# The first half block of the first layer's second product loaded during the counting

## What was changed

The load of half block 0 leaves `sync_blocks` and becomes a function of its own, which SyncE calls in the counting's loop after it has issued the stores of strip 16. By then it has waited until the 13 strips that the half block holds are stored. The slots are renumbered: half block h goes into slot (h + 2) % 3, so half block 0 takes the last slot, which no one-hot uses. The general path loads the half block again at its end.

```diff
+        def block_slot(h):
+            return blocks[:, (h + 2) % 3, :, :]
...
+        FIRST_HALF_AT = 16
...
                 e.dma_start(dstside_dram[s], strips[:, 2 + s % 2, :]).then_inc(s_dst_stored[s % 2], 16)
+                if s == FIRST_HALF_AT:
+                    for b in range(2):
+                        e.wait_ge(s_dst_stored[b], 16 * ((HALVES[0][1] + 1 - b) // 2))
+                    e.wait_ge(s_words_stored, 32)
+                    first_half_block(e, s_block[0])
             unless_covered(e, general_sync)
...
+        def first_half_block(e, loaded):
+
+            s0, s1 = HALVES[0]
+            e.dma_start(block_slot(0)[:, 0:s1 - s0, 0:BLOCKS[0][1] * P],
+                        dstside_dram.rearrange("s p n -> p s n")[:, s0:s1, 0:BLOCKS[0][1] * P]).then_inc(loaded, 16)
...
                     h = (layer * NB + bi) * 2 + hi
+                    if h == 0:
+                        continue
                     if layer == 0:
...
-                    e.dma_start(blocks[:, h % 3, 0:s1 - s0, 0:bn * P],
+                    e.dma_start(block_slot(h)[:, 0:s1 - s0, 0:bn * P],
...
-... blocks[0:SROWS, h % 3, s - s0, k * P:(k + 1) * P] ...
+... block_slot(h)[0:SROWS, s - s0, k * P:(k + 1) * P] ...
```

More of the change, by code:

```diff
@@ L345, in gnn_moe_kernel @@
                 clock += by
+        g_at["again"] = clock
+        clock += 16
         G_END = clock
@@ L372, in general_sync @@
                 e.dma_start(dstside_dram[s, 0:SROWS, :], g_dst_side).then_inc(s_general, 16)
+            e.wait_ge(s_general, g_at["again"])
+            first_half_block(e, s_general)
             e.wait_ge(s_general, G_END)
@@ L998, in tensor_nodes @@
                             for at, n in ((0, D + 1), (LOW, D)):
-                                ins = e.matmul(ps[:, node_bank(b0 + k), 0:n], blocks[0:SROWS, h % 3, s - s0, k * P:(k + 1) * P], ef[0:SROWS, s, at:at + n],
+                                ins = e.matmul(ps[:, node_bank(b0 + k), 0:n], block_slot(h)[0:SROWS, s - s0, k * P:(k + 1) * P], ef[0:SROWS, s, at:at + n],
                                                start=s == 0 and at == 0, stop=s == NS - 1 and at == LOW, skip_group_check=True)
@@ L1018, in tensor_second_product @@
                                 ins = e.matmul(ps[:, 2 * (n % 2) + fb, 0:w], ef[0:SROWS, s, part * LOW + fb * P:part * LOW + (fb + 1) * P],
-                                               blocks[0:SROWS, h % 3, s - s0, 0:w], start=s == 0 and part == 0, stop=s == NS - 1 and part == 1)
+                                               block_slot(h)[0:SROWS, s - s0, 0:w], start=s == 0 and part == 0, stop=s == NS - 1 and part == 1)
                                 if fb == FB - 1 and part == 1 and s == s1 - 1:
```

## The program it belongs to

```python
def _hypergraph_conv(x, hei, W, b, num_nodes, num_edges):
    src, he = hei[0], hei[1]
    xw = x @ W.T
    ones = jnp.ones((hei.shape[1],), x.dtype)
    deg_n = segment_sum(ones, src); deg_e = segment_sum(ones, he)
    edge_feat = b_inv[:, None] * segment_sum(xw[src], he)
    out = d_inv[:, None] * segment_sum(edge_feat[he], src)
    return out + b
```

## Where the time went without the edit

| what | value |
| --- | --- |
| time, median of 3 | 1094.64 us (1093.5 to 1095.98) |
| the profiled execution's own time | 1094.05 us |
| its span | 1092.2 us |
| TensorE busy, share of the span | 960.2 us, 88% |
| VectorE, ScalarE busy | 637.7 us, 394.9 us |
| TensorE, second product of the first layer (L999) | 1250 matmuls, 140.7 us busy, 7.4 us idle before them |
| counting, TensorE busy from 200 to 300 us | 99.03 us |
| stores of the turned counts, issued at | 241.38, 251.49, 261.60 us, ... |
| a load of a first half block (L547) | 1664 KB, median 9.9 us from issue to landing |

### One profiled run, no edit

How to read it: one execution, slowest core, us unless ns; L and a number is a source line. 1 busy time by engine, 2 the same in 40 slices (tenths; PEclk the granted TensorE clock), 3 DMA queues, 4 the chain that set the end, 5 groups by cost and what they waited for, 6 DMA issues and landing times. The chain is left out here.

```text
span 1092.2 us, 21993 instructions
## 1 busy us (share of the span) xinstructions
PE 960.2 (88%) x8293; PEld 757.7 (69%) x8293; DVE 637.7 (58%) x1705; ACT 394.9 (36%) x705; POOL 250.1 (23%) x296
## 2 busy tenths in 40 slices
PE   4788999999997999999999999999982599999930
PEld 1667898898896888878888755555661377777720
DVE  8776778778870565460000014567678577776736
ACT  6576778877761011110000013223332133333310
POOL 2200000000000111110000002445556466565510
PEclk9799999999998999999999999999885799999975
DMA  8643655654446778664444635455533122222256
GB/s 277 202 168 140 224 206 210 231 211 187 174 179 222 252 256 274 232 257 149 149 151 151 214 121 197 150 164 189 177 122 113 47 83 84 80 84 84 76 164 212
DMA packets 95894, 187.46 MB, mean 172 GB/s; under 512 B 6946, under 2 KB 70946, under 8 KB 95530
## 3 DMA queue, kind: packets, MB, share of 16 engines
q1 hardware_dynamic: 73850, 125.37, 32.6%
q0 software_dynamic: 18272, 56.14, 15.4%
q10 hardware_dynamic: 3664, 4.47, 1.3%
HBM read 109.07 MB, written 76.88 MB: 170 GB/s over the span
## 5 line engine op out<-in xcount | busy, mean ns | idle before, releaser
L973 PE MATMUL ps<-region 128*128 128x257 f16 x1250 | 165.2, 273 | 0.0
L999 PE MATMUL ps<-ef,blocks 125*128 125x257 f16 x1250 | 140.7, 274 | 7.4 <-DMA blocks<-counts_dst_side 7.4
L1018 PE MATMUL ps<-blocks,ef 125*128 125x512 f16 (+2 forms) x700 | 142.5, 365 | 1.1 <-DVE ef L1407 1.1
L936 PE MATMUL ps<-region 128*128 128x256 f16 x1250 | 140.1, 274 | 2.0 <-issue 2.0
L999 PEld LDWEIGHTS ps<-ef,blocks 125*128 125x128 f16 x1250 | 122.5, 98 | 25.6 <-issue 7.6
L936 PEld LDWEIGHTS ps<-region 128*128 128x128 f16 x1250 | 122.8, 98 | 19.3 <-issue 2.2
L973 PEld LDWEIGHTS ps<-region 128*128 128x128 f16 x1250 | 115.1, 98 | 12.1
L678 ACT ACTIVATE region<-ps 128x500 f16<-128x500 f32 (+1 forms) x175 | 95.6, 546 | 63.0 <-PE ps L907 61.2
L1018 PEld LDWEIGHTS ps<-blocks,ef 125*128 125x128 f16 x700 | 69.6, 101 | 68.8 <-issue 4.3
L1237 DVE TENSOR_TENSOR blocks<-edge_cols,iota_h 128x1024 f16<-128x1024 f16 (+1 forms) x175 | 109.3, 625 | 0.0
L907 PE MATMUL ps<-blocks 128*128 128x125 f16 x1250 | 101.4, 220 | 8.8 <-DVE blocks L1237 6.5
(11 more groups left out here) (251 smaller groups left out, 1236.3 us busy)
## 6 DMA issues: line engine op xcount, KB each, us to landing
ounts_src_side_then_rows<-region SPq DMA_DIRECT2D x25, 800.0 KB, 4.5
counts_dst_side<-region SPq DMA_DIRECT2D x25, 800.0 KB, 3.3
region<-ounts_src_side_then_rows SPq DMA_DIRECT2D x25, 800.0 KB, 4.5
blocks<-counts_dst_side SPq DMA_DIRECT2D x10, 1664.0 KB, 9.9
stage<-L_ffn_W POOLq DMA_DIRECT2D x32, 512.0 KB, 5.5
blocks<-counts_dst_side SPq DMA_DIRECT2D x10, 1536.0 KB, 6.7
weights_split<-region POOLq DMA_DIRECT2D x16, 512.0 KB, 6.1
region<-weights_split POOLq DMA_DIRECT2D x16, 512.0 KB, 5.8
```

Source lines behind the costliest of these rows:

```text
L936: ins = e.matmul(ps[:, bank, 0:D], counts[:, a, :], feat[:, a, part * LOW:part * LOW + D], start=a == 0 and part == 0, stop=a == NT - 1 an ...
L973: ins = e.matmul(ps[:, 4 + s % 2, 0:n], counts[:, a, :], feat[:, a, at:at + n], start=a == 0 and at == 0, stop=a == NT - 1 and at == LOW, ...
L999: ins = e.matmul(ps[:, node_bank(b0 + k), 0:n], blocks[0:SROWS, h % 3, s - s0, k * P:(k + 1) * P], ef[0:SROWS, s, at:at + n], start=s == 0 ...
L1018: ins = e.matmul(ps[:, 2 * (n % 2) + fb, 0:w], ef[0:SROWS, s, part * LOW + fb * P:part * LOW + (fb + 1) * P], blocks[0:SROWS, h % 3, s - s ...
```

## Forecast, written ahead of the run

TensorE was taken to bound the stages on both sides of the seam. Terms: 5.5 us earlier start plus 0.9 clock less 0.2 counting, 6.2 us, so 1094.6 to 1088.4 us; range 1085.8 to 1093.0.

## On the chip

Run time stayed within half a per cent, down by 0.28%.

| | median, us | lowest to highest | runs |
| --- | --- | --- | --- |
| before | 1094.39 | 1092.24 to 1096.76 | 20 |
| after | 1091.21 | 1088.09 to 1094.05 | 20 |

The ratio of after to before is 0.9972, 95% interval 0.9963 to 0.9981: 3.2 us faster at the medians, between 2.1 and 4.0 us by the interval. The forecast was 1088.4 us, 6.2 us faster. The range held the time; half of the gain did not come.

The account below looks back on a forecast made before the run.

Parts of the forecast that it names:

- The load as the cause: At the seam, TensorE's 7.37 us standstill ends with the first half block's load, which takes 8.0 us from its issue.
- The wait that ends last once the load is gone: At the seam, the column of ones is done at 334.15; TensorE should start near 334.4, 5.5 us earlier.
- ScalarE's unexplained 6.13 us: At the seam, ScalarE starts only at 339.65 after the same branch, though its scales are ready by 335.1.
- a way to no gain at all: At the seam, code fetch behind the second half block's load holds TensorE until 339.7; 1094.5 us; chance 0.10 within 0.2%.
- The clock: After the seam, the long pause costs 1.2 us of clock; a 2 us pause may keep it, 0.9 us counted.
- The row from 340 to 380 us: After the seam, granted clock is 0.97 where the neighbouring stretch has 1.00; 0.03 of 40 us, 1.2 us.
- The cost in the counting: In the counting, 1.66 MB more moves and the next count store queues behind the load; 0.2 us lost.
- The step that the shift passes through to the end: After the seam, TensorE has no further DMA wait in the first layer, so the earlier start reaches the end.

## Looking back

### Why half of the forecast gain came

The kernel is 3.2 us faster (ratio 0.9972, 0.9963 to 0.9981). The main cause is what the forecast named: TensorE no longer waits at the seam between the counting and the first layer's second product for the load of the first half block. Its idle time there fell from 7.37 to 3.42 us, by 3.95 us. With the load put back at the seam, and only the renumbered slots kept, the idle time was 7.41 us again and the ratio to the kernel before 0.9991 (0.9981 to 1.0). Between the counting and the second product every engine branches over a general path that this input does not take. With TensorE's branch left out of the kernel before, TensorE still waited 6.74 us and started 0.2 us after the load had landed. So the load was the wait.

The load as the cause and the direction were right; of the forecast's three terms, two missed.

- **The wait that ends last once the load is gone** was taken to be the column of ones that VectorE sets, with TensorE starting 0.25 us after it, 5.5 us earlier than before. It started 1.8 us after it, and the idle time fell by 3.95 us. This was the step that failed. The branch over the general path held TensorE: with the branch left out of TensorE's program alone, it started 0.36 us after the column, while ScalarE, which kept its branch, still stood still for 3.0 us. The times of the two kernels, 0.9964 (0.9952 to 0.9975) and 0.9972 (0.9963 to 0.9981) of before, don't part them; the traces do. The forecast had seen the sign of it (ScalarE's unexplained 6.13 us behind the same branch) but had priced it only as a way to no gain at all, a fetch held up by the next loads, with a chance of 0.10 for a time within 0.2%; its sum had no term for it. Loads were not needed for it: with the loads of the next half blocks issued only after TensorE had started, its idle time was still 3.51 us. The Trainium skill says why a branch can cost this, in "Runtime: NRT & Kernel Launch", section "Instruction fetch mechanics": a taken branch breaks the sequential prefetch, and a target outside the pages already held has to be fetched before execution goes on. The traces agree in effect: 3.42 us of idle with the branch, 1.96 us without it, and the latter ended by VectorE. They don't isolate the cause, as the reading of the branch's flag into a register left with it.
- **The clock** was to give back 0.9 us, on the reckoning that a pause of 2 us might keep it. It gave back nothing. Before, the mean granted clock of TensorE was 0.55 in the 3.00 us from the restart, a loss of 1.35 us; after, 0.60 in 4.00 us, a loss of 1.6 us. The levels are 1.2 GHz (0.50) and 2.4 GHz (1.00). Even the pause of 1.96 us, without the branch, lost 1.7 us. From trace to trace the loss varies: behind the three long pauses (6.74 to 7.41 us) it was 1.35 to 2.3 us, behind the three short ones (1.96 to 3.51 us) 1.6 to 3.0 us. So a difference of 0.2 us means little, but no short pause gave anything back. The row from 340 to 380 us that the forecast used (granted clock 0.97) reads 1.00 after the change only because the restart moved ahead of 340. With the pause filled by 55 unused products in the kernel before, still waiting for its load and without TensorE's branch, the clock stayed at 1.00 and the kernel took 0.9977 (0.9964 to 0.9989) of the time, against 0.9991 (0.9978 to 1.0004) without the products; its second product took 139.2 us instead of 140.5. "TensorE: Matmul & The Clock Gate" of the Trainium skill, section "HAM oscillation — how this bites in real kernels", describes the same thing: TensorE waits for a DMA, its clock drops, and the next burst starts slow. The trace of the kernel before agrees, with 0.55 in the 3.00 us behind its wait for the load.
- **The cost in the counting** was taken as 0.2 us, and the trace shows 0.1 (289.0 against 288.9 us). The way to it was rougher than thought: the early load took 12.3 us to land, not 8, the store behind it 12.0 us instead of 5.2, and ScalarE waited 2.0 us for that store. ScalarE had that slack, and TensorE lost nothing.

With the measured terms the sum is 3.9 at the seam, less 0.2 in the product and 0.1 in the counting: 3.6 us, within the interval of 2.1 to 4.0 us. The step that the shift passes through to the end holds by this agreement; the profiled execution of after doesn't show it, as it is the slowest of twenty and loses 3.6 us in stages that the change doesn't touch.

### What to carry to other kernels

When the load that ends a pause is moved away, list everything else that stands in the pause, branches included, and give each its own time: a row in which another engine stands at "issue" behind the same branch is a sign of its price (here 1.4 to 1.8 us after its inputs on ScalarE, 1.8 us on TensorE). Count the clock from the restart on, not from a fixed stretch, and don't count on a shorter pause to keep it: pauses of 1.96, 3.42 and 7.37 us lost 1.7, 1.6 and 1.35 us. Filling the pause kept it, in both kernels in which that was tried. Before a load is moved into a busy stage, look for slack in the stores queued behind it; here ScalarE's wait of 2.0 us cost TensorE nothing.

### What the runs showed of the hardware that was not expected

- With 55 products that nothing uses put into a wait for a DMA, the profile of the kernel shows its second product 1.3 us and its third 1.7 us shorter than in the same kernel without them. The times of the two, 0.9977 and 0.9991 of before, lie the same way, with intervals that overlap.
